# The query stage of a Perceiver block on one core: key products over 64 partitions, weights split in pieces by ScalarE and VectorE

**Profiler page.** How to read it: one execution, slowest core, us unless ns; L and a number is a source line. 1 busy time by engine, 2 the same in 40 slices (tenths; PEclk the granted TensorE clock), 3 DMA queues, 4 the chain that set the end, 5 groups by cost and what they waited for, 6 DMA issues and landing times. The chain is left out here.

```text
span 1857.7 us, 31667 instructions
## 1 busy us (share of the span) xinstructions
PE 1718.1 (92%) x9178; PEld 1411.1 (76%) x9178; DVE 1506.7 (81%) x2935; ACT 1228.4 (66%) x2208; POOL 178.2 (10%) x149
## 2 busy tenths in 40 slices
PE   4969999999999999999999999998878649999994
PEld 3757888888888888888888888885454339999994
DVE  6669989998998999899989989886348557878863
ACT  3438778778787787787787887865224237777761
POOL 4000000000000000000000000000017340000003
PEclk8989999999999999999999999998989869999997
DMA  5642322222222223222222222003840057666632
GB/s 175 241 157 82 90 66 76 80 63 74 75 82 68 79 61 89 66 74 84 59 76 75 81 71 80 25 23 95 290 157 1 1 198 227 210 205 227 215 107 80
DMA packets 170338, 199.02 MB, mean 107 GB/s; under 512 B 19080, under 2 KB 130848, under 8 KB 170272
## 3 DMA queue, kind: packets, MB, share of 16 engines
q1 hardware_dynamic: 168736, 194.00, 32.9%
q0 software_dynamic: 1536, 4.20, 0.7%
HBM read 153.53 MB, written 44.63 MB: 107 GB/s over the span
## 5 line engine op out<-in xcount | busy, mean ns | idle before, releaser
L707 ACT ACTIVATE s<-score,rnow 128x512 f32<-128x512 f32 (+1 forms) x416 | 286.7, 689 | 254.9 <-PE score L129 250.7
L127 PE MATMUL score<-qsh,tl 128*128 128x512 f32 (+1 forms) x832 | 331.7, 399 | 15.2 <-DVE qsl L766 12.9
L128 PE MATMUL score<-qsl,th 128*128 128x512 f32 (+1 forms) x832 | 326.0, 392 | 0.0
L129 PE MATMUL score<-qsh,th 128*128 128x512 f32 (+1 forms) x832 | 325.7, 391 | 0.0
L127 PE MATMUL acc<-ph,cl 128*128 128x512 f32 (+1 forms) x832 | 324.7, 390 | 0.8 <-DVE pl L745 0.7
L128 PE MATMUL acc<-pl,ch 128*128 128x512 f32 (+1 forms) x832 | 324.5, 390 | 0.0
L129 PE MATMUL acc<-ph,ch 128*128 128x512 f32 (+1 forms) x832 | 324.4, 390 | 0.0
L739 DVE TENSOR_TENSOR s<-s,misc 128x512 f32<-128x512 f32 (+1 forms) x416 | 281.6, 677 | 9.2 <-PE misc L670 8.1
L745 DVE TENSOR_TENSOR pl<-s,ph 128x512 fp32r<-128x512 f32 (+1 forms) x416 | 283.7, 682 | 1.6 <-ACT ph L688 1.6
L688 ACT ACTIVATE ph<-s 128x512 fp32r<-128x512 f32 (+1 forms) x416 | 259.0, 623 | 2.2 <-PE acc L129 1.7
L693 ACT ACTIVATE s<-s 128x512 f32<-128x512 f32 (+1 forms) x416 | 258.5, 621 | 2.1 <-DVE s L739 2.1
(11 more groups left out here) (254 smaller groups left out, 2998.7 us busy)
## 6 DMA issues: line engine op xcount, KB each, us to landing
raw<-in_ctx_in SPq DMA_DIRECT2D x192, 128.0 KB, 2.0
turned<-in_turned_in SPq DMA_DIRECT2D x48, 512.0 KB, 3.7
wr<-in_W SPq DMA_DIRECT2D x45, 512.0 KB
queries_scratch<-stage SPq DMA_DIRECT2D x32, 512.0 KB, 3.6
qr<-queries_scratch SPq DMA_DIRECT2D x64, 256.0 KB, 3.5
outputs_scratch<-o SPq DMA_DIRECT2D x64, 256.0 KB, 3.0
at<-outputs_scratch SPq DMA_DIRECT2D x16, 1024.0 KB, 7.4
wr<-in_Wg SPq DMA_DIRECT2D x15, 1024.0 KB
```

Source lines behind the costliest of these rows:

```text
L127: pe.matmul(out, wl, mh, start=first, stop=False, **more)
L128: pe.matmul(out, wh, ml, start=False, stop=False, **more)
L129: return pe.matmul(out, wh, mh, start=False, stop=last, **more)
L707: act.activation(s[0:n, u, t, :], score[0:n, slot(0, u, t) % 2, :], ACT.Copy, scale=rnow[0:n, t:t + 1]).then_inc(copied, 1)
```

**Starting point.**

- median of 3 runs: 1873.69 us (1869.34 to 1875.14)
- the profiled execution: 1859.5 us, span 1857.7 us
- busy share of the span: PE 92%, PEld 76%, DVE 81%, ACT 66%, POOL 10%
- granted TensorE clock, mean: 0.962
- stores of the query stage: 32 of 512 KB, 3.6 us median from issue to landing
- moved by DMA: 199.02 MB, 107 GB/s over the span

**Computes.**

```python
def cross_attention(x, context, Wq, Wkv, Wo, ln_g, ln_b):      # x 16x64x256, context 16x1601x256
    ctx = layernorm(context, ln_g, ln_b)
    q = x @ Wq                                                 # 16 heads of 64
    k, v = split(ctx @ Wkv)
    sim = einsum('bhid,bhjd->bhij', q, k) * scale
    out = einsum('bhij,bhjd->bhid', softmax(sim), v)
    return out @ Wo
x = x + cross_attention(layernorm(x), ctx_1024, ...)
x = x + self_attention(layernorm(x), ...)
x = x + experts(layernorm(x), ...)                             # top 2 of 8
```

**Patch.**

- A key product now reads only the 64 partitions of its head: `wkh` and `wkl` have no padding. The two heads of a pair are issued alternately, each into a bank of its own; the number of matmuls is the same. Two banks form a room, and there are three rooms.
- Wq is loaded in four pieces and the key weights in two, the gain row behind the first piece of each. ScalarE rounds a piece and VectorE subtracts; the pieces beyond the first are split between the pairs. The key weights are scaled, centred and split one pair at a time.
- The transposed tokens and the projected queries are rounded by ScalarE straight out of their bank and subtracted by VectorE from the same bank; the fp32 copies `hT` and `qf` are gone.
- GpSimd keeps the two roots and the small clearing of `st`.
- Of every four results ScalarE now copies three and VectorE one. The staging tile has three slots, and each 512 KB store waits for its own results.

Of the old text, the longer bodies are left out here, since they stand above.

```diff
--- before.py
+++ after.py
@@ -33,6 +33,7 @@
 TG = 4
 GROUPS = -(-KT // TG)
 EPS = 1e-5
+STAGES, CUTS = 3, 4
 SCALE = DH ** -0.5
 
 
@@ -61,7 +62,8 @@
         self.ve = sb(f"{tag}_ve", [P, TT], F32)
         self.rstd = sb(f"{tag}_rstd", [P, TT], F32)
         self.xn = sb(f"{tag}_xn", [P, TT, DIM], F32) if xn is None else xn
-        self.hT = sb(f"{tag}_hT", [P, DC, TOK], F32)
+        if not split:
+            self.hT = sb(f"{tag}_hT", [P, DC, TOK], F32)
         if split:
             self.hTh = sb(f"{tag}_hTh", [P, DC, TOK], F32R)
             self.hTl = sb(f"{tag}_hTl", [P, DC, TOK], F32R)
...
@@ -112,14 +120,20 @@
                 act.activation(self.hT[:, c, th * HALF:(th + 1) * HALF], self.ps[:, 2 * th + c, :],
                                ACT.Copy).then_inc(self.copied, 1)
 
-    def vector_split(self, v):
+    def scalar_high(self, act):
         for th in range(2):
-            cols = slice(th * HALF, (th + 1) * HALF)
-            v.wait_ge(self.copied, 2 * th + 2)
-            v.tensor_copy(self.hTh[:, :, cols], self.hT[:, :, cols]).then_inc(self.high, 1)
-            v.wait_ge(self.high, th + 1)
-            v.tensor_tensor(self.hTl[:, :, cols], self.hT[:, :, cols], self.hTh[:, :, cols].bitcast(F32),
-                            ALU.subtract).then_inc(self.low, 1)
+            for c in range(DC):
+                act.wait_ge(self.turned, 2 * th + c + 1)
+                act.activation(self.hTh[:, c, th * HALF:(th + 1) * HALF], self.ps[:, 2 * th + c, :],
+                               ACT.Copy).then_inc(self.high, 1)
+
+    def vector_low(self, v):
+        for th in range(2):
+            for c in range(DC):
+                cols = slice(th * HALF, (th + 1) * HALF)
+                v.wait_ge(self.high, 2 * th + c + 1)
+                v.tensor_tensor(self.hTl[:, c, cols], self.ps[:, 2 * th + c, :], self.hTh[:, c, cols].bitcast(F32),
+                                ALU.subtract).then_inc(self.low, 1)
 
 
 def three_passes(pe, out, wh, wl, mh, ml, first, last, **more):
@@ -226,72 +240,78 @@
         wqh = sb("wqh", [P, DC, HEADS * DH], F32R)
         wql = sb("wql", [P, DC, HEADS * DH], F32R)
         wk = sb("wk", [P, PAIRS, DIM], F32)
-
         gain_row = sb("gain_row", [P, DIM], F32)
-        wk_sum, wk_mean = sb("wk_sum", [P, PAIRS], F32), sb("wk_mean", [P, PAIRS], F32)
-        wkh = sb("wkh", [P, PAIRS, 2, DIM], F32R)
-        wkl = sb("wkl", [P, PAIRS, 2, DIM], F32R)
-        qf = sb("qf", [P, 2, TOK], F32)
+        wk_sum, wk_less = sb("wk_sum", [P, PAIRS], F32), sb("wk_less", [P, PAIRS], F32)
+        wkh = sb("wkh", [P, PAIRS, DIM], F32R)
+        wkl = sb("wkl", [P, PAIRS, DIM], F32R)
         qh = sb("qh", [P, 2, TOK], F32R)
         ql = sb("ql", [P, 2, TOK], F32R)
-        stage = sb("stage", [P, 2, 2, DC, B // 2, 2, NQ], F32)
-
...
+        stage = sb("stage", [P, STAGES, 2, DC, B // 2, 2, NQ], F32)
+
...
-        pieces = [(th, hh, c) for th in range(2) for hh in range(2) for c in range(DC)]
-
-        def low_keys(eng, hh):
-
-            r = slice(hh * DH, (hh + 1) * DH)
-            eng.wait_ge(wk_high, hh + 1)
-            eng.tensor_tensor(wkl[r, :, hh, :], wk[r, :, :], wkh[r, :, hh, :].bitcast(F32), ALU.subtract
-                              ).then_inc(wk_low, 1)
+        cut = lambda j: slice(j * HEADS * DH // CUTS, (j + 1) * HEADS * DH // CUTS)
+        head = lambda hh: slice(hh * DH, (hh + 1) * DH)
+
+        def act_taken(g):
+
+            return 3 * (g // 2) + 2 + g % 2
+
+        def dve_taken(g):
+
+            return g // 2 + g % 2
+
+        def room(g):
+
+            return bank[:, (0, 2, 6)[g % 3]:(0, 2, 6)[g % 3] + 2, :]
 
         with nc.Block() as block:
             @block.sync
             def _(sp):
...
+                def weights(j):
+                    sp.dma_start(wq[:, :, cut(j)], Wq.rearrange("(c p) n -> p c n", p=P)[:, :, cut(j)]
+                                 ).then_inc(wq_in[j], 16)
+
+                keys = WkT.rearrange("(j p) d -> p j d", p=P)
+                weights(0)
+                sp.dma_start(wk[:, 0:2, :], keys[:, 0:2, :]).then_inc(wk_in[0], 16)
                 sp.dma_start(gain_row[:, :], g_row.rearrange("(a d) -> a d", a=1).broadcast_to([P, DIM])
                              ).then_inc(row_in, 16)
+                weights(1)
+                sp.dma_start(wk[:, 2:PAIRS, :], keys[:, 2:PAIRS, :]).then_inc(wk_in[1], 16)
+                for j in range(2, CUTS):
+                    weights(j)
...
                 for p in range(PAIRS):
                     for th in range(2):
-                        sp.wait_ge(k_act, 4 * p + 2 * (th + 1))
-                        sp.wait_ge(k_dve, 4 * p + 2 * (th + 1))
                         for c in range(DC):
+                            g = 4 * p + 2 * th + c
+                            sp.wait_ge(k_act, act_taken(g))
+                            wait(sp, k_dve, dve_taken(g))
                             dst = QT[p, :, c, th * B // 2:(th + 1) * B // 2, :]
...
             @block.gpsimd
             def _(pool):
-                pool.memset(wkh[:, :, :, :].bitcast(F32), 0.0).then_inc(wk_zero, 1)
...
-                pool.tensor_tensor(wql[:, :, :], wq[:, :, :], wqh[:, :, :].bitcast(F32), ALU.subtract
-                                   ).then_inc(wq_low, 1)
-                pool.memset(wkl[:, :, :, :].bitcast(F32), 0.0).then_inc(wk_zero, 1)
...
-                low_keys(pool, 0)
                 pool.memset(cx.st[:, :, :], 0.0).then_inc(st_zero, 1)
                 pool.wait_ge(c_ve, 2)
                 cx.pool_root(pool, halfpow, c_rstd, c_shift, 0)
@@ -301,11 +321,13 @@
                 ln.tensor_turn(pe)
 
                 def project(p):
+                    if p % 2 == 0:
+                        pe.wait_ge(wq_low, p // 2 + 1)
                     for th in range(2):
                         if p >= 1:
-                            pe.wait_ge(q_copied, 2 * (p - 1) + th + 1)
+                            pe.wait_ge(q_low, 2 * (p - 1) + th + 1)
                         else:
-                            pe.wait_ge(ln.low, th + 1)
+                            pe.wait_ge(ln.low, DC * (th + 1))
                         for c in range(DC):
                             w = slice(p * P, (p + 1) * P)
                             t = slice(th * HALF, (th + 1) * HALF)
@@ -313,92 +335,120 @@
                                              ln.hTh[:, c, t], ln.hTl[:, c, t], c == 0, c == DC - 1)
                         m.then_inc(q_made, 1)
 
-                pe.wait_ge(wq_low, 1)
                 project(0)
                 for p in range(PAIRS):
                     if p + 1 < PAIRS:
                         project(p + 1)
...
+                    pe.wait_ge(wk_low, p + 1)
+                    for th in range(2):
+                        pe.wait_ge(q_low, 2 * p + th + 1)
+                        for c in range(DC):
+                            g = 4 * p + 2 * th + c
+                            if g >= 3:
+                                pe.wait_ge(k_act, act_taken(g - 3))
+                                wait(pe, k_dve, dve_taken(g - 3))
+                            t = slice(th * HALF, (th + 1) * HALF)
+                            w = slice(c * P, (c + 1) * P)
+                            for n, (wx, qx) in enumerate(((wkl, qh), (wkh, ql), (wkh, qh))):
+                                for hh in range(2):
+                                    m = pe.matmul(room(g)[:, hh, :], wx[head(hh), p, w], qx[head(hh), p % 2, t],
+                                                  start=n == 0, stop=n == 2)
+                                    if n == 2:
+                                        m.then_inc(k_made, 1)
+
+            def take(eng, copy, p, th, c, hh, mine):
+
+                g = 4 * p + 2 * th + c
+                eng.wait_ge(k_made, 2 * g + hh + 1)
+                if p >= STAGES:
+                    eng.wait_ge(stored[p % STAGES], 64 * (p // STAGES))
+                copy(stage[:, p % STAGES, th, c, :, hh, :],
+                     room(g)[:, hh, :].rearrange("p (b t) -> p b t", t=NQ)).then_inc(mine, 1)
 
             @block.scalar
             def _(act):
...
+                def high_weights(j):
+                    act.wait_ge(wq_in[j], 16)
+                    act.activation(wqh[:, :, cut(j)], wq[:, :, cut(j)], ACT.Copy).then_inc(wq_high, 1)
+
+                def high_keys(p):
+                    act.wait_ge(wk_meaned, p + 1)
+                    act.activation(wkh[:, p, :], wk[:, p, :], ACT.Identity, bias=wk_less[:, p:p + 1]
+                                   ).then_inc(wk_high, 1)
+
+                def high_queries(p):
                     for th in range(2):
                         act.wait_ge(q_made, 2 * p + th + 1)
                         if p >= 2:
...
+                            act.wait_ge(k_made, 2 * (4 * (p - 2) + 4))
+                        act.activation(qh[:, p % 2, th * HALF:(th + 1) * HALF], bank[:, 4 + th, :],
+                                       ACT.Copy).then_inc(q_high, 1)
```

(116 more changed lines are left out.)

28 lines of the change are left out of this document (removed).

**Effect.** New time over old: 0.985, so faster.

The changed kernel takes 1841.12 us, median of 4 runs (1836.55 to 1846.15), where the kernel before takes 1871.51 us (4 runs, one more than the three in the table above): 0.985 of the time, 95% interval 0.9827 to 0.9873. It is faster clear of the noise, by less than 2%. Measured again beside it on another occasion it took 1841.24 us against 1869.12 us, 0.9852 (0.9826 to 0.9878). The profiled execution took 1836.55 us.

The account below looks back on a forecast made before the run. TensorE, ScalarE, VectorE and the stores were taken as near-equal limits: about 50 us plus 4 us at low clock from 15 us, last matmul at 69 to 72 us, some 28 us earlier. Predicted 1846 us, range 1837 to 1860 us.

Parts of the forecast that it names:

- The front: Start of the query stage: first projection at about 15 us, no stall of its second half, steady part about 15 us ahead.
- The overlap: Key products: the two heads use disjoint halves of the array and overlap, 96 pairs at 227 ns each.
- What that overlap is worth by itself: Steady part on TensorE: 96 projections and 96 overlapping pairs take 44 us instead of 65 us.
- Four limits so near each other: Steady part: TensorE 44 us, ScalarE about 43 us, VectorE about 47 us, stores 43 us, so about 50 us counted.
- 4 us at low clock at the start: Query stage from 15 us on: 4 us added to the 50 us for matmuls at low clock.
- The drain: Behind the query stage's last matmul: the drain and everything after it stay as they are.
- The rival: Query stage: only the overlap fails, the front still gives 12 to 15 us, 1860 us; no chance of its own given.

**Why the prediction was right.**

The time forecast, 28 us less with a range from 1837 to 1860 us, was met: 1841.12 us, 30.4 us less by the medians, and 23.8 us earlier at the first score of the next stage in the traces. The main cause is that TensorE gets through the query stage's matmuls earlier and faster: first projection at 15.8 instead of 25.9 us, and from there to the last key product 56.0 instead of 73.1 us. The largest part is that the two heads' key products run at once: with the zero padding put back, so that they can't, the kernel took 1854.81 us against 1841.24 us, and its next stage's first score came at 106.2 us against 88.0 us.

- **The front, forecast at 15 us with the first projection at 15 us: right, with one cause missed.** It starts at 15.75 us, 10.1 us earlier, and the stall between its two halves (it had resumed at 31.9 us) is gone. With the query weights in one piece instead of four it started at 19.4 us, so the pieces give 3.6 us of the 10.1; that the rest comes from splitting the tokens ahead of most key weights is read from the traces, no run put that order back alone. I had put that stall to the order of the splits. It came from GpSimd: VectorE's second split of the tokens took 5.44 us beside a GpSimd subtraction of 4.76 us, where the first took 1.23 us. With that subtraction given to VectorE and nothing else changed, the split took 1.23 us, the stall was gone and the kernel took 1864.25 us against 1868.05 us. The Trainium skill, "SBUF — State Buffer", section "Who interferes with whom", says that the two engines share a pair of ports as an exclusive lock, and that a VectorE instruction with two inputs in SBUF contends with a GpSimd instruction that reads SBUF; the traces agree: VectorE's subtraction began 0.4 us after GpSimd's and ended 1.1 us after it. The scaling of the key weights, ahead of the first projection, lost some 2 us in the same way (4.02 us beside another GpSimd subtraction, where an operation of its size took 2.29 us); that is read from the traces alone. Part of the change's gain is thus that GpSimd no longer splits anything.
- **The overlap, forecast at 0.227 us for two matmuls: right.** Two matmuls on the two halves of the array start together, and the next two 0.23 us later. The Trainium skill says under "TensorE: Matmul & The Clock Gate", section "Part 3: Packing small matmuls — row/col tiling", that small matmuls placed in different tiles of the array run concurrently in it. This trace agrees.
- **What that overlap is worth by itself: not seen.** I had credited it with 21 us of TensorE time (44 us instead of 65) before asking who empties the banks. Put into the kernel before with nothing else it was worth nothing (1870.06 against 1869.12 us): TensorE waited 14.5 us for VectorE's copies, which stood behind the split of the next queries, and its clock fell in the gaps. With a third pair of banks it gained 7.4 us, and with ScalarE making three copies of four besides, 16.3 us. The Trainium skill warns of this in "TensorEngine Tiling (Array Packing)", section "PSUM Bottleneck": tiling speeds TensorE but not the copies out of PSUM. The traces agree, with one difference: VectorE was idle for 40 to 50% of the time, and its copies came late because of the order of its work. That is read from the timeline; the runs changed the banks and the shares, not the order alone.
- **"Four limits so near each other", 50 us for the steady part: right number, wrong reason.** I had taken ScalarE, VectorE, the stores and TensorE itself as limits of nearly the same size. The first three did not hold TensorE up: with the weights split early no matmul waited for another engine on this stretch. With half of the stores left out the stretch took 48.0 us and with all of them 48.3 us; with two staging slots instead of three it was unchanged. What lengthened it from 48.3 to 56.0 us was a wait that I had not looked for: three times 2.2 us for the later pieces of the query weights, which ScalarE and VectorE split only after the copies of the pair that TensorE has already left behind, and a fall of the clock to half after one of them, about 1.5 us by an estimate (some 3 us at half the rate). With those pieces split earlier the kernel took 1831.96 us.
- **4 us at low clock at the start: wrong.** In the kernel before, a dozen of the first projection matmuls started 0.43 us apart, at the lower clock. In the changed kernel they start 0.23 us apart almost from the first (in variants of it one to eight were slow). Just behind the transposes the clock is at full in both kernels; before, TensorE then idled for 11.65 us and the clock was at half from 18.1 us, now it idles for 0.2 us. These 4 us and the 50 us make 54 us, by chance near the 56.0 us measured.
- **The drain, forecast to stay as it is: wrong by 2.5 to 3.5 us.** From the last key product to the first score it takes 16.8 us, in a second trace 15.8 us, instead of 13.3 us. TensorE is done sooner than the DMA engines are: they moved 404 GB/s at a share of 1 between 70 and 78 us. With half of the stores left out the same stretch was 11.4 us, against 15.8 us with all.
- **The rival, that only the overlap fails and the front still gives 12 to 15 us: its time met, its size not shown.** The variant with the zero padding put back took 14.3 us less than the kernel before by the medians (7 to 16 us by the interval). Its first score came only 6.1 to 7.8 us earlier than in the two traces of before: it kept 5.5 us of waits for the weights and lost 2.2 us to the clearing of the padding on GpSimd.

The term-by-term sum was: 15 us at the front, about 13 us from the overlap, nothing at the drain. Measured to the first score: 10.1 us from the earlier start, 17.1 us on the stretch behind it (3.1 of which are TensorE's idle time in the stall, which I had put to the front), less 3.5 us at the drain. Had the waits for the weights not been there, the gain would have been some 9 us larger and the time below the range I gave: several errors, a wait missed against a low clock feared and limits that did not bind, cancelled.

**What to carry to other kernels.**

When one engine is made faster, follow the order of work on the engines that feed and empty it: a copy that frees a bank, or a split that feeds the next product, must not stand behind work that nobody waits for yet. Here the overlap alone was worth 0 us, and 16 us once the copies were shared otherwise and had one more room. If an operand is cut in pieces, split each piece in idle time ahead of its need; four pieces that came late were slower than one that came whole (1841 against 1835 us, first score at 88.0 against 84.6 us), and four that came early were the best (1832 us, 80.0 us; the intervals of the last two times overlap, their first scores lie 4.6 us apart). Work given to GpSimd is not free where VectorE is on the path: look for VectorE operations of one form with very different durations.

**What was unexpected of the hardware.**

- The expert stage, which the change does not touch, took from 308.9 to 318.6 us in two executions of the same kernel, while the attend stage took 1172.5 to 1174.0 us in every trace here. A difference of a few us between two spans says nothing here; the time of a marker at the end of the changed stage does.
- Some VectorE operations stand still while GpSimd works, by far more than they take themselves: 5.44 instead of 1.23 us beside a subtraction, 5.12 instead of 2.67 us for eight operations beside a clearing of memory, and in one trace 8.04 us instead of 0.41 us. That last one stood through two GpSimd operations, a subtraction and a clearing, and ended 0.2 us after the second. A reduction beside a clearing lost nothing (2.29 us). In the case of 8.04 us GpSimd began at 11.72 us, amid the normalising; in the first trace of before it began at 12.36 us, as the normalising ended, and held up the next operation instead, from 15.00 us on (4.02 us instead of 2.29 us). Such a collision can come and go with the landing time of a transfer.
- The granted clock fell to half 1.4 us after TensorE had resumed from a wait, not during it, and behind only one of three waits of the same 2.2 us. In a second trace of the changed kernel it fell 1.0 us after TensorE had resumed, and behind the third wait instead of the second.
- Going over from full-width to half-width matmuls costs little: between the two kinds the starts lie 0.32 us apart (21.45 to 21.77 us) instead of 0.23 us.
- Writes of 512 KB in rows of 512 B ran at 401 to 414 GB/s at a share of 1 of the DMA engines.
